# Two lanes of layers with their own rooms and banks, and 32-column value products, in a four-layer graph network

### What does this kernel compute?

```python
# layer 0: graph convolution, batch norm over all 32 graphs
A = adj + I;  A_hat = deg^-1/2 * A * deg^-1/2
out = relu(batchnorm(A_hat @ (h @ W.T + b)));  x = x + out + res_weight * h
# layer 1: 8 heads of 32, masked where adj == 0
scores = Q @ K.T / sqrt(32);  out = softmax(masked scores) @ V;  x = x + out @ Wo.T + bo
# layer 2: MLP on the neighbours' sum
h = (eps * h + adj @ h) @ W1 + b1                 # 256 -> 1024
x = x + silu(rmsnorm(h) * w) @ W2 + b2
# layer 3: graph attention, 4 heads of 64
e = leaky_relu(e_i + e_j), masked;  x = x + softmax(e) @ (h @ W3)
```

### What was edited?

Graphs 0 and 2 form lane 0, graphs 1 and 3 lane 1. Each lane has its own SBUF buffers, its own semaphores and four of the eight PSUM banks; within a lane many buffers share a room (the layer 2 activations and layer 3 probabilities lie where the attention's q was, `hsq` and `d_hT` where k was). The orders are new: two attentions stand side by side, then layers 2 and 3 of two graphs, then the next two graphs. The tensor order holds no `w.` steps any more (the matmuls ahead of the second pass stay). In the output bank of attention, two heads were two products of 64 columns, laid out so that four copies of 32 rows took them; now they are four products of 32 columns, and two copies of 64 rows take them. Scores go bank by bank through three banks of a lane, with an exponential of 512 columns for each, where they went by pairs of banks with 1024 columns.

```diff
+def place_units(l):
+    first = ["HT", "Q", "K", "V"]
+    early = [(n, 0 if l else i % 2) for i, n in enumerate(first)] + [(f"NAT{j}{p}", p) for j in range(K * T) for p in range(2)]
...
+        def rooms(i):
+            L = Lane()
+            L.hid, L.q_parts = twins(f"q_room{i}", P, H1, N)
+            L.k_room, L.k_parts = twins(f"k_room{i}", P, H1, N)
+            L.probs3 = [L.hid[:, 0:T], L.hid[:, T:2 * T]]
+            L.hsq, L.d_h, L.d_hT = L.k_room[:, 0:RING], rows_of(L.k_room[:, 4:6]), L.k_room[:, 6:8]
...
-        pair = [ctx.enter_context(nc.psum_tensor(f"pair{i}", [P, 2, N], f32)) for i in range(2)]
-        obank = ctx.enter_context(nc.psum_tensor("obank", [P, N], f32))
-        bank = [ctx.enter_context(nc.psum_tensor(f"bank{i}", [P, N], f32)) for i in range(3)]
+        banks = [ctx.enter_context(nc.psum_tensor(f"banks{i}", [P, 4, N], f32)) for i in range(2)]
...
+        def at(g):
+            return lanes[g % 2], g // 2
+        def bank_of(g, name):
+            return banks[g % 2][:, UNIT[g // 2][name][0]]
...
             def sort_high(i, places):
-                    if g > 0:
-                        for p in range(2):
-                            sp.wait_ge(*a_filled[p].upto(g - 1, A_FILLS))
+                    if l > 0:
+                        for name in (("SUM2", "SUM3"), ("V30", "V31", "E"))[i]:
+                            sp.wait_ge(*full(g - 2, name))
...
             def a_exp(h, q):
-                    a_take(g, U_ST + 2 * h + q, pT[:, h % 2, 2 * q:2 * q + 2, :], ACT.Exp, scale=DH1 ** -0.5)
+                    for b in range(2):
+                        k, u = 2 * q + b, unit_of(h, q) + b
+                        act.wait_ge(*L.filled[2].upto(l, u + 1))
+                        nc.scalar.activation(L.pT[:, h % 2, k, :], banks[g % 2][:, u % 3, :], ACT.Exp,
+                                             scale=DH1 ** -0.5).then_inc(L.copied[2].sem, 1)
...
             def a_head(n):
-                    for i, (out_row, sum_row) in enumerate(((0, DH1), (3 * DH1, 2 * DH1))):
-                        h = 2 * n + i
-                        to = slice(h * DH1 % P, h * DH1 % P + DH1)
-                        nc.scalar.activation(att1T[to, h * DH1 // P, :], obank[out_row:out_row + DH1, :], ACT.Copy)
-                        last = nc.scalar.activation(rden1[to, :], obank[sum_row:sum_row + DH1, :], ACT.Copy)
+                    to = slice(2 * n * DH1 % P, 2 * n * DH1 % P + 2 * DH1)
+                    nc.scalar.activation(L.att1T[to, n // 2, :], obank[0:2 * DH1, :], ACT.Copy)
+                    last = nc.scalar.activation(L.rden1[to, :], obank[2 * DH1:4 * DH1, :], ACT.Copy)
...
             def a_scores(h, q):
-                    dst, full = a_free(g, U_ST + 2 * h + q)
...
+                        dst = banks[g % 2][:, u % 3, :]
+                        if u >= 3:
+                            pe.wait_ge(*L.copied[2].upto(l, u - 2))
...
             def a_values(n, q):
                     for k in (2 * q, 2 * q + 1):
-                        two_heads = v1[:, k * H1 // 2 + n].rearrange("p c d -> p (c d)")
-                        for i in range(2):
-                            last = nc.tensor.matmul(obank[2 * DH1 * i:2 * DH1 * (i + 1), :],
-                                                    two_heads[:, DH1 * i:DH1 * (i + 2)], pT[:, i, k, :],
-                                                    start=k == 0, stop=k == T - 1)
+                        for row, (i, part) in enumerate(((0, 0), (1, 2), (0, 1), (1, 1))):
+                            last = nc.tensor.matmul(banks[g % 2][DH1 * row:DH1 * (row + 1), 3, :], L.v1[:, k * H1 // 2 + n, part, :],
+                                                    L.pT[:, i, k, :], start=k == 0, stop=k == T - 1,
+                                                    tile_position=(0, DH1 * row))
...
 ORDER = {
     "tensor": """
-p.flip:0 w.first:7 p.q0:0 p.q1:0 p.k0:0 p.k1:0 p.v0:0 p.v1:0 w.first:5 a.nat0:0 w.first:8 a.nat1:0 w.first:10 a.nat2:0
-w.first:8 a.nat3:0 w.first:8 a.nat4:0 w.first:10 a.nat5:0 w.first:8 a.nat6:0 w.first:8 a.nat7:0 w.first:8 a.shift:0
...
+p.flip:0 p.q0:0 p.flip:1 p.q1:0 p.k0:0 p.k1:0 p.q0:1 p.q1:1 p.v0:0 p.k0:1 p.v1:0 p.k1:1 a.nat0:0 p.v0:1 a.nat1:0
+p.v1:1 a.nat2:0 a.nat0:1 a.nat3:0 a.nat4:0 a.nat1:1 a.nat5:0 a.nat2:1 a.nat6:0 a.nat7:0 a.nat3:1 a.shift:0 a.nat4:1
+a.scores00:0 a.scores10:0 a.scores01:0 a.nat5:1 a.scores11:0 a.values00:0 a.scores20:0 a.values01:0 a.nat6:1
...
+a.values31:1 b.agg0:0 a.wo1:1 a.wo0:1 b.hid0:0 b.hid2:0 b.hid1:0 b.hid3:0 b.hid4:0 b.hid7:0 b.hid6:0 b.hid5:0 b.agg0:1
+b.agg1:1 b.sum:0 b.hid3:1 b.spread:0 b.hid0:1 b.hid1:1 b.hid2:1 b.hid4:1 b.hid6:1 b.hid7:1 b.hid5:1 b.out20:0 b.sum:1
...
```

More of the change, by code:

```diff
@@ L31 @@
 ROW_LOW = 32
-A_FILLS = 18
 O_FILLS = 1 + H1 // 2
-B_FILLS = (8, 8, 6 + 2 * H3)
+QK_LOADS = 25
 RING = 4
+def place_units(l):
+    first = ["HT", "Q", "K", "V"]
+    early = [(n, 0 if l else i % 2) for i, n in enumerate(first)] + [(f"NAT{j}{p}", p) for j in range(K * T) for p in range(2)]
+    mlp = [("WO0", 0), ("WO1", 1), ("AGG0", 2), ("AGG1", 3), *((f"HID{t}", t % 4) for t in range(KH)), ("MS", 0), ("RB", 1),
+           ("OUT0", 2), ("OUT1", 3), ("HT0", 0), ("HT1", 1), ("E", 2), ("VT", 3)]
+    last = [("V30", 0 if l else 2), ("V31", 1 if l else 3)]
+    for h in range(H3):
+        last += [(f"SPR{h}", 2 + h % 2 if l else 2), (f"SUM{h}", h % 2 if l else 3)]
+    used, at = [0] * 4, {}
+    for name, p in early + [("SCORES", 2)] + mlp + last:
+        at[name] = p, used[p]
+        used[p] += T * H1 if name == "SCORES" else 1
+    return at, used
+UNIT, UNITS = zip(*(place_units(l) for l in range(2)))
 YC = D + 2
@@ L39 @@
 BN_VAR, BN_SCALE, BN_SHIFT = 11, 12, 14
-LEAD = 2
 E_SHIFT, Z_MAX, Y_MIN = 40.0, 95.0, -126.0
 NO_EDGE = -32768.0
+class Lane:
+    pass
 class Signal:
@@ L70 @@
[L70 to L74, removed]
@@ L273, in two, with twins @@
-        def two(t, a, b):
-            return t[:, a:b, :].rearrange("p (c a) (b d) -> p c (a b) d", c=2, d=D)
-        c_at = [pT[:, 0], pT[:, 1], p3T]
-        c_parts = [w[:, :, :].rearrange("p (x k) n -> p x k n", x=2) for w in (q_parts, k_parts)]
-        c_x = [hid[:, 2 * i:2 * i + 2, :].rearrange("p a (b d) -> p (a b) d", d=D) for i in range(ABUF)]
-        c_xres = hid[:, 6:8, :].rearrange("p a (b d) -> p (a b) d", d=D)
-        c_pair_sum, c_col_sum = att1T, row_buf
-        c_hs = [b_at[:, :, i * D:(i + 1) * D] for i in range(2)]
+        def twins(name, *shape):
+            t = sb(name, *shape)
+            size = 4 * int(np.prod(shape[1:]))
+            return t, nc.alloc_sbuf_tensor_at(f"{name}_r", list(shape), f32r, offset=nc.sbuf_base - size)
@@ new lines, in rows_of @@
+        def rows_of(t):
+            return t.rearrange("p a (b d) -> p (a b) d", d=D)
+        def rooms(i):
[4 more added lines that the diff above has]
+            L.hsq, L.d_h, L.d_hT = L.k_room[:, 0:RING], rows_of(L.k_room[:, 4:6]), L.k_room[:, 6:8]
+            L.b_h = rows_of(L.k_room[:, 0:2])
+            L.pT, high_low = twins(f"pT{i}", P, 2, T, N)
+            L.x_o, L.x_r = rows_of(L.pT[:, 0, 0:K]), rows_of(L.pT[:, 0, K:T])
+            L.a_h = L.x_o
+            L.q_high, L.k_high = (high_low[:, 0, K * n:K * (n + 1)] for n in range(2))
+            L.q_low, L.k_low = (high_low[:, 1, K * n:K * (n + 1)] for n in range(2))
+            L.self_at = L.pT[:, 1, T - 1].rearrange("p (t n) -> p t n", n=P)
+            L.h_room, L.hT = twins(f"h_room{i}", P, 2, K, N)
+            L.att1T, L.rden1, row_buf = L.h_room[:, 0], L.h_room[:, 1, 0], L.h_room[:, 1, 1]
+            L.shiftT = row_buf[2 * ROW_LOW:2 * ROW_LOW + H1].bitcast(f32r)
+            L.v1 = sb(f"v1_{i}", P, T * H1 // 2, 3, DH1)
+            L.edge_room = sb(f"edge_room{i}", P, 2, N)
+            L.node_edge = L.edge_room[:, :, :].bitcast(bf16).rearrange("p a (b n) -> p (a b) n", n=N)
+            L.edge = L.edge_room[:, 0, :].bitcast(mybir.dt.uint8).rearrange("p (t n) -> p t n", n=N)
+            L.hsum = L.edge_room[:, 1, :]
+            L.vT = [L.hsum[r] for r in key_rows]
+            L.at_room = sb(f"at{i}", P, max(T * N, 2 * T * YC * i))
+            L.at = L.at_room[:, 0:T * N].rearrange("p (t n) -> p t n", n=N)
+            L.v3 = L.at_room[:, 0:T * H3 * (DH3 + 1)].rearrange("p (h d) -> p h d", d=DH3 + 1)
+            L.zq, L.yk = L.at[0:H3, T - 1], L.at[ROW_LOW:ROW_LOW + H3, T - 1]
+            L.x_mid = sb(f"x_mid{i}", P, T, D)
+            L.x3 = sb(f"x3_{i}", P, T, D)
+            L.u_parts = sb(f"u_parts{i}", P, N, dt=f32r)
+            L.minus_max = sb(f"minus_max{i}", P, (T - 1) * H1 + P)
+            L.ln = {n: sb(f"ln_{n}{i}", P, T, w) for n, w in (("st", 6), ("mv", 2), ("ve", 2), ("rs", 1), ("sh", 1))}
+            L.ms, L.rrms = (sb(f"{n}{i}", P, T) for n in ("ms", "rrms"))
+            L.top = sb(f"top{i}", ROW_LOW + H3, 1)
+            L.vcol = sb(f"vcol{i}", P, 2, T, H3)
+            L.rden3 = sb(f"rden3_{i}", P, 2, T, 1)
+            L.rden_c = sb(f"rden_c{i}", P, N // DH1)
```

(163 more changed lines are left out.)

1047 lines of the change are left out of this document (452 added, 595 removed).

### What did one profiled run look like?

The page is one execution under the profiler, slowest core; times in us unless marked ns, Lnnn a source line. Parts: engine busy times, 40 slices in busy tenths (PEclk is TensorE's granted clock), DMA queues, the critical chain, the costliest instruction groups (busy, mean ns, idle before and its releaser), DMA issues.

```text
span 897.4 us, 13783 instructions; the slowest of 8 cores (884.0 to 897.4 us)
## 1 busy us (share of the span) xinstructions
PE 840.1 (94%) x5018; PEld 679.2 (76%) x5018; DVE 596.9 (67%) x1173; ACT 456.5 (51%) x749; POOL 258.3 (29%) x374
## 2 busy tenths in 40 slices
PE   1899999999999998989998999899998999999987
PEld 1899999999999997755565557556685766788867
DVE  4778878777877745585564778764987549446435
ACT  2867866786786672107513871438623466143020
POOL 6554445445544521200011420213101131114000
PEclk9999999999999999999999999889997999999999
DMA  8669676456536710450080107110064000200000
GB/s 228 174 194 298 170 202 210 154 170 179 192 119 188 234 49 0 133 103 1 1 211 1 48 1 164 47 25 1 1 171 88 1 1 1 70 1 1 24 0 24
DMA packets 55426, 87.08 MB, mean 97 GB/s; under 512 B 4896, under 2 KB 26272, under 8 KB 55360
## 3 DMA queue, kind: packets, MB, share of 16 engines
q1 hardware_dynamic: 55360, 86.21, 34.5%
HBM read 67.25 MB, written 6.29 MB: 82 GB/s over the span
## 4 chain that ended last, share of the span: by engine, by line
PE 77%; DVE 11%; ACT 5%; issue 3%; POOL 3%; DMA 1%; DVEq 0%; SPq 0%; POOLq 0%; ACTq 0%
PE pair L1532 21%; PE obank L1543 7%; PE bank L1800 6%; PE bank L1866 5%; PE bank L1507 5%; PE obank L1726 4%; PE pair L1507 3%; PE bank L1543 3%; PE bank L1755 3%; PE bank L1878 3%; PE pair L1709 3%; PE bank L1517 3%; DVE minus_max L1294 2%; PE bank L1820 2%; PE pair L1708 2%
## 5 line engine op out<-in xcount | busy, mean ns | idle before, releaser
L1532 PE MATMUL pair<-wqkv_s,q_parts 128*128 128x258 f32 x768 | 105.1, 293 | 5.5 <-DVE wqkv_s L1076 5.5
L1532 PEld LDWEIGHTS pair<-wqkv_s,q_parts 128*128 128x128 f32 x768 | 98.1, 194 | 5.9 <-issue 5.5
L1532 PE MATMUL pair<-w_room,k_parts 128*128 128x258 f32 x768 | 101.8, 288 | 0.0
L1532 PEld LDWEIGHTS pair<-w_room,k_parts 128*128 128x128 f32 x768 | 95.2, 190 | 0.0
L873 ACT ACTIVATE pT<-pair 128x1024 f32<-128x1024 f32 x64 | 64.5, 1026 | 54.3 <-PE pair L1709 45.1
L1294 DVE TENSOR_REDUCE minus_max<-pair 128x2 f32<-128x1024 f32 x64 | 75.5, 1216 | 21.9 <-PE pair L1678 21.7
L666 POOL TENSOR_TENSOR diag<-diag,minus_half 128x8 f32<-128x8 f32 x32 | 79.8, 2493 | 19.7 <-DVE diag L1062 19.6
L1543 PE MATMUL obank<-y_s 128*128 128x258 f32 x256 | 79.1, 390 | 0.0
L801 ACT ACTIVATE b_at<-hid,diag 128x256 f32<-128x256 f32 x128 | 66.2, 590 | 9.4 <-POOL diag L721 9.4
L831 ACT ACTIVATE y_s<-pair,diag 128x257 f32<-128x257 f32 x128 | 57.1, 466 | 26.7 <-PE pair L1532 26.6
L1283 DVE TENSOR_TENSOR pT<-pT,node_edge 128x1024 f32<-128x1024 f32 x32 | 41.1, 1288 | 41.2 <-ACT pT L873 41.1
(11 more groups left out here) (238 smaller groups left out, 1670.5 us busy)
## 6 DMA issues: line engine op xcount, KB each, us to landing
pT<-in_adjT SPq DMA_DIRECT2D x44, 512.0 KB, 6.6
hid<-in_x SPq DMA_DIRECT2D x32, 512.0 KB, 7.7
p3T<-in_adjT SPq DMA_DIRECT2D x20, 512.0 KB, 6.6
a_at<-in_adjT SPq DMA_DIRECT2D x8, 512.0 KB, 5.2
b_at<-in_adjT SPq DMA_DIRECT2D x8, 512.0 KB, 4.9
k_parts<-high_parts SPq DMA_DIRECT2D x32, 128.0 KB, 2.5
q_parts<-high_parts SPq DMA_DIRECT2D x32, 128.0 KB, 5.8
x_res<-hid SPq DMA_DIRECT2D x4, 512.0 KB, 6.0
```

The source lines that it names most:

```text
L1532: i = nc.tensor.matmul(agg_sum[t], c_parts[g % 2][:, a, k, t * P:(t + 1) * P], c_hs_parts[g % 2][:, b, k, :], start=k == 0 and n == 0, sto ...
```

### How fast was the old version?

| | us |
|---|---|
| median of 3 runs | 895.69 (894.22 to 896.03) |
| the profiled execution, its own time | 899.17 |
| its span on core 3, the slowest | 897.4 |
| spans of the 8 cores | 884.0 to 897.4 |
| mean granted TensorE clock of the 8 cores, share of full speed | 0.981 to 0.994 |
| PE busy over the span | 840.1 |
| DVE, ACT, POOL busy | 596.9, 456.5, 258.3 |

### What happened to the run time?

The edit saved 3.9% of the run time.

The changed kernel takes 860.97 us (median of 4 runs, 858.03 at the lowest) against 894.96 us: the ratio is 0.9609, 95% interval 0.9574 to 0.9644, faster by 3.9%. The forecast was 877, range 850 to 910. Both medians are of four runs; one of the changed kernel's four was disturbed (900.04), and such runs are left out of every ratio here and of the times that are given as a pair.

The account below looks back on a forecast made before the run. The prediction took the second pass as bound by latency as much as by TensorE. From 355 us it added 55 to first scores, 55 for remaining attention, 322 of TensorE work and 90 of stalls and slow clock: 877 us, range 850 to 910.

Parts of the forecast that it names:

- The unread matmuls: Second pass: 93.8 us of TensorE busy time nobody reads, standing where one graph alone waits for maxima, exponentials or layer steps.
- The thin stretches: Row maxima at each pair's start, some 39 us for two graphs: TensorE underfed about 30 us, then about 20.
- Stalls and slow clock: Second pass from 355 us: 90 us added to the sum for stalls and slow clock.
- 55 us from 355 to the first scores: Start of the second pass: 55 us until the first scores.
- 55 for the rest of two attentions: After the first scores: 55 us for the rest of two attentions.
- 322 of TensorE work: After the first two attentions: 322 us of TensorE work for what remains of the second pass.
- The value products and copies: Attention output: twice the value instructions cost about 8 us more if four run side by side; copies fall to two of 0.59 us.
- The way to be slower: Thin stretches without fills: clock falls to half, 32-column products run two at a time, about 50 us more, 915; slower 0.24.

### Why was the prediction right, and the term that was mis-sized?

**The main cause.** The kernel became faster because TensorE spends less of the second pass without work: two graphs in the same phase fill each other's waits, and none goes through the pass alone. From 355 us to the end the kernel before had 128.8 us in which TensorE did nothing that is read (35.0 idle, 93.8 of unread matmuls), the changed kernel 50.6. Of these 78.2 us, 41.4 went back, as the work that is read took 455.0 us at a mean clock of 0.89, where it had taken 413.6 at 0.97. What is left, 36.8 us on the slowest cores of the two profiled executions, is the gain; the medians are 895.0 and 861.0. The waits were not all in the stretches with one graph. Of the 338 unread matmuls, 131 stood where graph 0 was alone and 74 where graph 3 was, and the other 133 where the old order had two graphs in different phases.

Two runs bear this out. With one lane alone, two graphs took 783.9 us and left TensorE idle for 144.5; with both lanes, four graphs took 860.6, so the second lane adds 76.7 us where the first needed 429 (783.9 less the 355 before it); the clock has a part in that, 0.73 with one lane and 0.89 with both. The old kernel without its unread matmuls took 930.9 us with TensorE idle for 104.0, so that of two kernels without fills the new one is 70 us ahead; 53 us of this are idle time. A third run says less. With the same buffers, banks, products and copies, but one lane started 100 us late, the kernel took 982 us. That is 51 us more than the old kernel without its unread matmuls, in which the graphs stood alike, so the untuned lists of steps probably take a part, and the run shows only that the buffers, banks, products and copies do not give the gain by themselves.

**The unread matmuls.** The forecast put them (93.8 us busy) into the waits of a lone graph and did not take their leaving for a gain. The second half held; the first is right for 205 of the 338. Leaving them out of the old kernel cost 36 us: the granted clock fell to 0.50 at the maxima of the first graph, with TensorE busy 5.09 of 20 us, and to 0.50 at the end. The Trainium skill, page "TensorE: Matmul & The Clock Gate", section "Part 1: The HAM clock gate", says that an idle array falls to 1.2 GHz and that activity brings 2.4 back. The trace agrees: four products for the maxima took 0.80 us there and 0.51 in the kernel before.

**The thin stretches.** The forecast had VectorE's maxima, 39 us for two graphs, as what keeps TensorE underfed for 30 us at the first pair of graphs and 20 at the second. The place held: VectorE was busy 16.7 to 18.3 of 20 us there, TensorE was idle for 13.3 of 40 us and for 6.4 of 40, and the clock fell to 0.59 and 0.53 in the worst 20 us. The first scores were forecast at 410 us and came at 412.8. What the forecast did not read in the diff: each pair of banks is now waited for alone, and VectorE's idle time before the maxima fell from 21.9 to 9.7 us.

**Stalls and slow clock, the mis-sized term.** The forecast had 55 us from 355 to the first scores, 55 for the rest of two attentions, then 322 of TensorE work and 90 of stalls and slow clock. Measured on the slowest core: 58 to the first scores, 68 to the last value product at 481, and 380 from there to the end at 860.6. Of the 380, 58 are more than the 322 of work, not 90: TensorE was idle for 28 and busy for 351, which is 29 above the 322, at a mean clock of 0.90. The attention stretch was 13 us longer than forecast and the rest 32 us shorter; with the 3 us at the start the sum came out 16 too high. The forecast's stalls were an estimate and no row carried them. It is partly luck that 877 came within 2%: the errors had opposite signs, and the measured 58 hold a stretch at a clock of 0.81 that the forecast did not have. Cores 2 to 5, without that stretch, ended at 840.9 to 848.3 us; there the term was too large by still more.

**The value products and copies.** The forecast was 8 us lost if four narrow products run side by side as two wide ones do, and ScalarE relieved. No row gave the 8 us, and they did not appear: 512 products of 32 columns were busy for 62.0 us, 256 of 64 for 61.5. This agrees with the Trainium skill, page "TensorEngine Tiling (Array Packing)", section "Theoretical Speedup", which gives a tiling factor of 4 and up to four times the speed for a dimension of at most 32. This part is the smaller share of the gain: with the old products and copies in the changed kernel it took some 7 us more (866.8 and 867.3 against 861.0), and alone in the old kernel it gave 2 (ratio 0.9974, interval 0.9953 to 0.9995). It is worth more beside a second attention: from first score to last value 71.8 us instead of 76.3 for one pair of graphs.

**The way to be slower.** The forecast named the fall of the clock together with narrow products that run two at a time, about 50 us more and 915 in all; 877 and 50 are 927. The first half came and the second did not. The clock is still a cost, but fills where the maxima are taken were no cure: with three unread matmuls ahead of each pair of products the clock there was 0.99, on the slowest core, and the kernel took 877.3 us, because the fill came between a freed bank and its product, and VectorE's idle time before the maxima grew from 9.7 to 34.5 us. The first scores came 12.9 us later, and the rest of the attention took as long as without fills.

**What stays open.** The scores by halves of a pair were not tried alone: with four banks in a lane the old pairs would leave no second buffer. The exponentials went from 64.5 to 67.4 us on ScalarE; what the earlier start of each bank is worth is argued, not shown. Waiting for each pair of banks alone at the maxima was not tried in the old kernel either, so its share of the gain is open. Nor is the effect of own rooms told apart from the order, since the old buffers do not hold two attentions at once.

### What carries over to other kernels?

Where one item's chain goes through four engines in steps of a microsecond, it leaves waits that a second item in the same phase can fill, if it has its own buffers and banks. Run one item alone and then both, and compare: the difference is what the second one really costs. Before judging such a change, split the busiest engine's time into work that is read, filler work, and idle time, and put the clock beside it; the total alone hides that one grew while the other shrank.

In this kernel filler matmuls paid where they stood in waits, and cost time where they stood between a freed bank and its product. Leave them out to see what they give. Before adding them, compare filler and product together with the pace of the engine that frees the bank.

When a change swaps copies for more products, test it with all its neighbours in place, as its worth differed here between orders.

### What did the runs show of the hardware?

A clock between 1.2 and 2.4 GHz was not expected. From 780 us to 840 us of the changed kernel, cores 0, 1, 6 and 7 were granted 0.81 throughout with TensorE nearly always busy, cores 2 to 5 1.00. The timeline of the same code, first on core 1, then on core 5:

```profile
779.70 10.68 PE L1795 MATMUL banks<-w_s,q_room 128*128 128x256 f32 x40
```

```profile
779.74 2.32 PE L1795 MATMUL banks<-w_s,q_room 128*128 128x256 f32 x10
```

That is 267 ns for each against 232. The cores with 0.81 spanned 853.5 to 860.6 us, the others 840.9 to 848.3, so the metric, the slowest core, may carry some 12 us of it (860.6 - 848.3). That is an estimate, as the cores of the kernel before spread as widely, 884.0 to 897.4, and all eight stood at 1.00 from 780 to 840 us. In two more runs of the changed kernel (859.5 and 858.0 us) the cores with the lower mean clock were again neighbours in pairs, 0 to 5 in the one, and 0, 1, 4 and 5 in the other. No other kernel here shows 0.81 in two slices of 5 us in a row on any core of its second pass; why this one does is not shown. The Trainium skill, page "TensorE: Matmul & The Clock Gate", section "Part 1: The HAM clock gate", describes a limiter of peak current that takes a die to 13/16 of full speed, 0.81, when three of its cores run dense matmuls. The level agrees; here it held two cores of each die and not the other two, and the measurement decides.

Sixteen instructions of 32 columns took the time of eight of 64, 1.92 us in the changed kernel and 1.94 in the kernel before:

```profile
420.96 1.92 PE L1719 MATMUL banks<-pT,v 128*32 128x512 f32 x16
```

```profile
426.83 1.94 PE L1726 MATMUL obank<-pT,v 128*64 128x512 f32 x8 [0.17 <-ACT rden L929]
```
